# A graph kernel with two residual layers: who issues ScalarE's window loads and when, one bias as a matrix product, half-size copies in the sort

## The chip, the core and the metric

The kernel runs on one core of a Trainium2 chip. The metric is the device time of one execution in microseconds. Everything is float32. The core's engines run their own instruction streams and meet through semaphores: TensorE (PE in the profile), VectorE (DVE), ScalarE (ACT), GpSimd (POOL) and SyncE (SP). ACT, SP and POOL also issue DMAs; a register load or a DMA that one of them issues stands in the same instruction stream as its other work. ACTq and SPq are the instructions of those streams that use no data path.

## The reference

```python
# 100,000 nodes x 64 features; 50,000 edges (src, dst), attributes 50,000 x 32
seg_sum = segment_sum(edge_attr, src);  cnt = segment_sum(1, src)
seg_max = where(cnt > 0, segment_max(edge_attr, src), 0)
h = relu(concat([seg_sum, seg_max, seg_sum / max(cnt, 1), u[0]]) @ W1 + b1)
x = layernorm(x + h @ W2 + b2)                     # layer 0
aggr = segment_sum(x[dst], src)                    # layer 1
x = layernorm(x + relu(aggr @ W.T + b))
```

`layernorm` takes mean and variance over the 64 features, with no scale and no shift.

## The kernel before

**The sort.** The edges are sorted by `src` in SBUF, in a 128 x 512 array. VectorE compares and exchanges keys at a distance `d` with a minimum and a maximum over 128 x 256 keys (`exchange`, L1186 to L1197). Levels 10 to 16 also compare across partitions: the array is turned by TensorE into the PSUM banks `p_turn`, ScalarE copies it to SBUF (`KT[0]` or `K[0]`, L751, 14 copies of 128 x 512), and VectorE goes on from there. These steps follow one another: turn, copy, exchange, turn.

**Layer 0** runs over 98 groups of 512 sorted edges, two to a step. GpSimd gathers a group's edge rows with four indirect DMAs (`l0_gather`, L655), VectorE makes running sums and maxima, TensorE multiplies, VectorE adds the bias (`l0_delta`, L1352), and GpSimd scatters the group's rows into `delta_table` with four indirect DMAs (`l0_scatter`, L659). GpSimd first gathers `AHEAD = 4` groups, waits for indices and for the table's first fill, and then alternates gather of group g + 4 and scatter of group g. Between the steps, finished tiles of 2048 nodes are normed and stored to `x1_table` and, multiplied by W, to `xw_table`. What is not done by the last step is done in a loop of "left" tiles (`left_tile`, L1473 on VectorE; L576 and L577 on SyncE load a tile, L882 to L906 on ScalarE). VectorE lets that loop begin after it has waited for `x1_out`, the landing of all earlier `x1_table` stores, and increments `left_dve`, on which SyncE's first two loads wait.

**Layer 1** first makes `edge_rows`: GpSimd gathers `xw_table` rows by `dst`, 1024 sorted edges in eight indirect DMAs, and stores them with their node numbers (`l1_keep`, L717). It does this 49 times and waits for nobody but its own stores. At the same time 49 tiles of 2048 nodes (16 blocks of 128) are worked off. The sorted rows of a block lie together, so each block loads one window of 128 rows of 65 numbers from its first row on (`win`, 32.5 KB, at a row number read from `starts` into a register at L433 just before). A tile's windows may be loaded when `rows_out` shows that enough of `edge_rows` is stored (`need`) and when the products of the tile two before it are done (`g_psum`), as there are two `win` buffers. SyncE loads nine of a tile's windows (L596) and ScalarE seven (L919). With them in place, for tile t:

- VectorE: `l1_rel` (L1540) turns node numbers into lanes, and `l1_hot` (L1547) builds the 0/1 matrices, in two halves.
- TensorE: `add_rows` (L1111) multiplies them with the windows into PSUM `gp[t % 2]`, 32 passes a tile.
- VectorE: `l1_bias` (L1555) adds b to each half, from PSUM to `gz`; ScalarE: `l1_relu` (L926) on each half.
- VectorE: `l1_mean` (L1560, L1564), `l1_centre` (L1568 adds `x1_in`, L1573 subtracts the mean); ScalarE: `l1_square` (L930); VectorE: `l1_variance` (L1577); ScalarE: `l1_deviation` (L934, the root); VectorE: `l1_scale` (L1583, L1587); ScalarE: `l1_store` (L938).

The order is written out by hand. VectorE's iteration t is: rel(t+1), hot(t+1, lower half), bias(t, lower), hot(t+1, upper), bias(t, upper), variance(t-1), mean(t), scale(t-1), centre(t). ScalarE's iteration t is: two window loads for tile t+2, relu of the lower half, one load, relu of the upper half, two loads, deviation(t-1), store(t-1), square(t), then the opening of tile t+3 (`windows_open`, L909: wait for `g_psum`, load `need`, wait for `rows_out`) and its first two loads. SyncE's iteration t is: nine windows of tile t, then `x1_in` of tile t (L599), which waits for z of tile t-2.

## Time and profile before

| | us |
|---|---|
| three executions | 1844.37, 1853.14, 1854.11 (median 1853.14) |
| the profiled execution | 1841.47 |
| its span | 1839.7 |
| VectorE busy | 1367.7 (74%) |
| GpSimd busy | 1199.6 (65%) |
| TensorE busy | 1059.5 (58%) |
| ScalarE busy | 666.7 (36%) |

The profiled execution is 11.7 us below the median. Its stages in the slices of the page: the sort up to about 170 us, layer 0 up to about 1230 us, layer 1 after it. TensorE's granted clock is full in the sort and 0.5 (1.2 GHz) in all of layer 1. In the timeline view a row gives the start, the duration, the engine, the line and the operation, and in brackets how long the engine sat idle before it and what ended that; several equal instructions can be one row (x4).

### The profile page before, as it was taken

How to read it: one execution, taken by the hardware profiler on the slowest of the kernel's cores; microseconds unless marked ns; L12 is line 12 of the kernel's file. 1: busy time of each engine (PE TensorE's matmuls, PEld its weight loads, DVE VectorE, ACT ScalarE, POOL GpSimd, SP SyncE). 2: the span in 40 equal slices, each digit the busy share in tenths (PEclk: the TensorE clock that was granted, in tenths of full speed). 3: DMA queues.
4: the chain of work that ended last, by engine and by line, in shares of the span. 5: the costliest groups of instructions: out<-in, count | busy, mean ns of one | idle time of the engine just before them, and what ended most of it. 6: DMA issues, size and time to landing. Idle time of an engine off the chain costs nothing. (4 is left out here: it accounts for less than half of the span.)

```text
span 1839.7 us, 21047 instructions
## 1 busy us (share of the span) xinstructions
PE 1059.5 (58%) x4207; PEld 853.2 (46%) x4207; DVE 1367.7 (74%) x2252; ACT 666.7 (36%) x1430; POOL 1199.6 (65%) x1301
## 2 busy tenths in 40 slices
PE   0111557667666776676667666622566666666663
PEld 0010335445444554454445544521566666666663
DVE  9468666776677667766776677654799999999897
ACT  0000135555555555555555555420122222222222
POOL 0002677777777777777777777617777777777750
PEclk9999997665665656666655666565555555555555
DMA  5564456445544554455445544533677777777773
GB/s 111 159 260 175 160 152 207 137 142 153 165 136 141 156 164 136 141 158 162 136 142 159 160 139 144 182 108 73 164 192 203 195 189 194 199 195 193 189 177 94
DMA packets 226118, 296.38 MB, mean 161 GB/s; under 512 B 146667, under 2 KB 146963, under 8 KB 225772
## 3 DMA queue, kind: packets, MB, share of 16 engines
q1 hardware_dynamic: 118847, 174.20, 30.3%
q0 software_dynamic: 42336, 54.31, 13.8%
q10 hardware_dynamic: 64788, 66.40, 11.0%
q14 instruction: 113, 0.92, 0.2%
q8 instruction: 34, 0.56, 0.1%
HBM read 157.73 MB, written 137.01 MB: 160 GB/s over the span
## 5 line engine op out<-in xcount | busy, mean ns | idle before, releaser
L655 POOL DMA_INDIRECT ring<-edge_pairs,pair_idx x392 | 377.8, 964 | 176.3 <-issue 117.9
L655 POOL DMA_INDIRECT ring<-xw_table,dst_idx x392 | 373.1, 952 | 156.9 <-issue 115.0
L659 POOL DMA_INDIRECT delta_table<-ring,row_idx x392 | 384.7, 981 | 131.6 <-issue 114.2
L1046 PE MATMUL wide<-feats,w 96*128 96x512 f32 x196 | 192.0, 1081 | 267.7 <-DVE feats L1344 267.7
L787 ACT ACTIVATE wide<-pair_tile,xneg 128x64 f32<-128x64 f32 x720 | 178.3, 299 | 211.5 <-DVE xneg L1359 205.7
L1111 PE MATMUL wide<-pair_tile 128*128 128x64 f32 x800 | 177.2, 423 | 118.3 <-DVE pair_tile L1547 118.3
L1111 PEld LDWEIGHTS wide<-pair_tile 128*128 128x128 f32 x800 | 172.5, 332 | 124.0 <-DVE pair_tile L1547 124.0
L1111 PE MATMUL feat_banks<-pair_tile 128*128 128x64 f32 x768 | 170.1, 423 | 103.2 <-DVE pair_tile L1547 103.2
L1053 PEld LDWEIGHTS p_rows<-w,hidden_ring 128*128 128x128 f32 x784 | 193.0, 330 | 50.6 <-issue 50.6
L1111 PEld LDWEIGHTS feat_banks<-pair_tile 128*128 128x128 f32 x768 | 165.6, 332 | 107.7 <-DVE pair_tile L1547 107.7
L1046 PEld LDWEIGHTS wide<-feats,w 96*128 96x128 f32 x196 | 46.0, 292 | 352.9 <-DVE feats L1344 352.9
L1053 PE MATMUL p_rows<-w,hidden_ring 128*128 128x64 f32 x784 | 185.9, 432 | 0.0
L1069 PE MATMUL wide<-w_two,pair_tile 128*128 128x128 f32 x784 | 157.0, 382 | 17.3 <-ACT pair_tile L807 16.9
L1069 PEld LDWEIGHTS wide<-w_two,pair_tile 128*128 128x128 f32 x784 | 149.1, 293 | 32.7 <-ACT pair_tile L807 31.6
L926 ACT ACTIVATE p_rows<-pair_tile 128x512 f32<-128x512 f32 x98 | 58.9, 601 | 225.0 <-DVE pair_tile L1555 116.7
L1315 DVE TENSOR_TENSOR wrong<-ring,node_at 128x4 f32<-128x4 f32 x98 | 16.1, 164 | 155.2 <-DMA ring<-edge_pairs,pair_idx 112.8
L1339 DVE TENSOR_TENSOR_SCAN feats<-floor_ring,feats,feat_banks 32x512 f32<-32x512 f32 x98 | 124.4, 1269 | 3.2
L1336 DVE TENSOR_TENSOR_SCAN feats<-same_b,feats,feat_banks 32x512 f32<-32x512 f32 x98 | 123.8, 1263 | 3.4 <-DMA floor_ring<-flags 2.4
L930 ACT ACTIVATE pair_tile<-pair_tile 128x1024 f32<-128x1024 f32 x49 | 51.8, 1056 | 196.4 <-DVE pair_tile L1573 196.4
L1547 DVE TENSOR_TENSOR pair_tile<-wide,pair_tile 128x1024 f32<-128x1024 f32 x98 | 119.4, 1219 | 1.7
L1039 PE MATMUL feat_banks<-ident,ring 128*32 128x128 f32 x392 | 85.9, 363 | 52.1 <-DVE ring L1320 50.4
L826 ACT ACT_TABLE_LOAD x47 | 60.3, 1283 | 136.3 <-issue 136.3
(251 smaller groups left out, 1709.6 us busy)
## 6 DMA issues: line engine op xcount, KB each, us to landing
delta_table<-c_tile SPq DMA_DIRECT2D x49, 512.0 KB, 2.7
pair_tile<-delta_table SPq DMA_DIRECT2D x49, 512.0 KB, 5.7
x_table<-pair_tile ACTq DMA_DIRECT2D x49, 512.0 KB, 4.6
pair_tile<-x_table SPq DMA_DIRECT2D x49, 512.0 KB
pair_tile<-in_x SPq DMA_DIRECT2D x48, 512.0 KB, 4.5
xw_table<-pair_tile SPq DMA_DIRECT2D x44, 512.0 KB, 2.8
pair_tile<-edge_rows SPq DMA_DIRECT2D x441, 32.5 KB
edge_rows<-ring POOLq DMA_DIRECT2D x49, 260.0 KB
```

The source lines that it names most:

```text
L655: pool.indirect_dma_start(out=target, out_offset=None, in_=table, in_offset=bass.IndirectOffsetOnAxis(ap=at, axis=0)).then_inc(ready, 16)
L659: pool.indirect_dma_start(out=table, in_=source, in_offset=None, out_offset=bass.IndirectOffsetOnAxis(ap=at, axis=0)).then_inc(ready, 16)
L787: ins = act.activation(xc_p[:, k, :], x_in[at][:, c, :], ACT.Identity, bias=xneg[:, c:c + 1])
L826: act.activation(std_warm[:], eps[:], ACT.Sqrt)
L1039: ins = pe.transpose(p_feat[n][0:EFEAT, t:COLS:TILES], pairs[g % RP][:, t, 0:EFEAT], ident[:])
L1046: pe.matmul(hid_p, w1[:], feats[n][:], start=True, stop=True).then_inc(hid_psum, 1)
L1053: ins = pe.matmul(p_rows[:, n, t, :], hidden[n][:, t:COLS:TILES], w2[:], start=True, stop=True)
L1069: ins = pe.matmul(x_banks[:, h, k_in * P:(k_in + 1) * P], xt[:, h, k_in * P:(k_in + 1) * P], w_two[:], start=True, stop=True)
L1111: ins = pe.matmul(gp[t % 2][:, c, :], hot[t % 2][:, c, :], win[t % 2][:, c, 0:FEAT], start=True, stop=True)
L1336: dve.tensor_tensor_scan(feats[n][0:EFEAT, :], same_b[at][0:EFEAT, :], p_feat[n][0:EFEAT, :], feats[1 - n][0:EFEAT, COLS - 1:COLS], ALU.mu ...
L1339: dve.tensor_tensor_scan(feats[n][EFEAT:2 * EFEAT, :], floor_b[at][:], p_feat[n][0:EFEAT, :], feats[1 - n][EFEAT:2 * EFEAT, COLS - 1:COLS] ...
L1547: dve.tensor_tensor(hot[t % 2][:, rows, :], rel[:, rows].unsqueeze(2).broadcast_to([P, TROWS // 2, P]), lanes[:, rows, :], ALU.is_equal).t ...
```

## The change

- **Sort.** ScalarE copies only the upper keys of each pair at the first distance of a phase (128 x 256); VectorE takes the lower keys of that first exchange straight from PSUM.
- **Layer 0.** GpSimd gathers six groups instead of four before its waits; the gathers of groups 4 and 5 in the loop fall away. The order after them is as before.
- **Left tiles.** VectorE increments `left_dve` once the last `x1` is computed (`x1_ready`); the wait for `x1_out` moves ahead of the write of `x1` inside the loop. SyncE and ScalarE read `done` and `left` earlier.
- **Windows.** ScalarE takes blocks 0 to 6 of a tile and SyncE 7 to 15 (before: 9 to 15 and 0 to 8). ScalarE waits for `need_low`, made from the start of block 6, and SyncE for `need`, from block 15.
- **ScalarE's order** in iteration t: relu lower, relu upper, deviation(t-1), opening of tile t+2 and all seven loads, store(t-1), square(t).
- **SyncE** loads `x1_in` of tile t-1 after the windows of tile t.
- **Bias.** For the lower half TensorE first writes b into the PSUM bank (`ones_row` 1 x 128 times `b_row` 1 x 512), the products add to it, and ScalarE's relu reads PSUM. VectorE keeps only the upper half's bias.

```diff
             for n in range(2 * (LEVELS - ROW_LEVELS)):
                 act.wait_ge(turned, n + 1)
                 to = KT[0] if n % 2 == 0 else K[0]
-                act.activation(to[:], p_turn[n % 2], ACT.Copy).then_inc(untangled, 1)
+                d = 2 ** (ROW_LEVELS - 1) if n % 2 else 2 ** (n // 2)
+                act.activation(upper_of(to[:], d), upper_of(p_turn[n % 2], d), ACT.Copy).then_inc(untangled, 1)
...
+EARLY = 6
-            for g in range(AHEAD):
+            for g in range(EARLY):
                 l0_gather(g)
-                if g + AHEAD < GROUPS:
+                if EARLY <= g + AHEAD < GROUPS:
                     l0_gather(g + AHEAD)
                 l0_scatter(g)
...
-            dve.wait_ge(x1_out, 16 * (PLAN - FIRST))
+            dve.wait_ge(x1_ready, TURNED)
             dve.sem_inc(left_dve, LD)
...
-                for first in range(0, SP_WINDOWS, BATCH):
+                for first in range(ACT_WINDOWS, TROWS, BATCH):
...
-                if t >= 2:
-                    sp.wait_ge(z_ready, t - 1)
-                sp.dma_start(x1_in[t % 2], ...)
+                if t >= 1:
+                    l1_x1(t - 1)
...
             for t in range(2):
                 windows_open(t)
                 windows(t, 0, ACT_WINDOWS)
-            windows_open(2)
-            windows(2, 0, 2)
             for t in range(STEPS):
-                if t + 2 < STEPS:
-                    windows(t + 2, 2, 4)
                 l1_relu(t, 0)
-                if t + 2 < STEPS:
-                    windows(t + 2, 4, 5)
                 l1_relu(t, 1)
-                if t + 2 < STEPS:
-                    windows(t + 2, 5, ACT_WINDOWS)
                 if t >= 1:
                     l1_deviation(t - 1)
+                if t + 2 < STEPS:
+                    windows_open(t + 2)
+                    windows(t + 2, 0, ACT_WINDOWS)
+                if t >= 1:
                     l1_store(t - 1)
                 l1_square(t)
-                if t + 3 < STEPS:
-                    windows_open(t + 3)
-                    windows(t + 3, 0, 2)
...
             def add_rows(t, h):
                 pe.wait_ge(hot_ready, 2 * t + h + 1)
...
+                if h == 0:
+                    pe.matmul(gp[t % 2][:, 0:HALF_ROWS, :].rearrange("p c f -> p (c f)"), ones_row[:], b_row[:],
+                              start=True, stop=False)
...
                 if t < STEPS:
-                    l1_bias(t, 0)
+                    l1_bias(t)
                 if t + 1 < STEPS:
                     l1_hot(t + 1, 1)
-                if t < STEPS:
-                    l1_bias(t, 1)
```

## Rows read from the trace of the kernel before

**Rows 1.** The page: span, and shares of the chain by line.

```profile
span 1839.7 us, 21047 instructions
...
ACTq L919 7%; ACTq L433 3%; DVE pair_tile L1573 3%; DVE pair_tile L1568 3%; DVE c_tile L1587 2%; DVE z_out L1587 2%; ACT p_rows L926 1%; POOL ring L655 1%; ACT zstd L934 1%; ACT pair_tile L930 1%; DVE wide L1583 1%; ACTq L912 0%; DMA pair_t
```

**Rows 2.** Timeline of one tile's iteration in layer 1.

```profile
1500.89 0.18 DVE L1540 TENSOR_SCALAR wide<-pair_tile 128x16 f32<-128x16 f32 x1
...
1502.07 2.80 ACTq L919 DMA_DIRECT2D pair_tile<-edge_rows  x4
...
1502.38 7.09 PE L1111 MATMUL wide<-pair_tile 128*128 128x64 f32 x32 [3.70 <-DVE pair_tile L1547]
...
1503.97 0.68 DVE L1555 TENSOR_TENSOR pair_tile<-feat_banks,b_b 128x512 f32<-128x512 f32 x1
...
1504.57 1.21 DVE L1577 TENSOR_REDUCE zvar<-pair_tile 128x16 f32<-128x1024 f32 x1
...
1506.30 1.15 ACTq L919 DMA_DIRECT2D pair_tile<-edge_rows  x2
1506.48 1.23 DVE L1560 TENSOR_REDUCE gsum<-p_rows 128x16 f32<-128x1024 f32 x1 [0.71 <-ACT p_rows L926]
...
1511.65 0.18 DVE L1540 TENSOR_SCALAR wide<-pair_tile 128x16 f32<-128x16 f32 x1
```

**Rows 3.** The chain, in order of time: start, duration, what (ScalarE's square and loads).

```profile
1501.00 0.29 ACT pair_tile L930
...
1502.07 0.37 ACTq L919
...
1502.89 0.34 ACTq L919
```

**Rows 4.** All rel instructions of layer 1, by line; then one of them.

```profile
L1540 DVE TENSOR_SCALAR wide<-pair_tile x49: 178/180/191, 1269.3 to 1807.6; 128x16 f32<-128x16 f32 x49
```

```profile
1301.42 0.19 DVE L1540 TENSOR_SCALAR wide<-pair_tile 128x16 f32<-128x16 f32 x1 [0.25 <-DMA pair_tile<-edge_rows]
```

**Rows 5.** Timeline of two consecutive stores by GpSimd.

```profile
1506.87 0.75 POOL L717 DMA_DIRECT2D edge_rows<-ring  x1
...
1517.78 0.75 POOL L717 DMA_DIRECT2D edge_rows<-ring  x1
```

**Rows 6.** Timeline near the end: a variance and the root that waits for it.

```profile
1811.33 1.21 DVE L1577 TENSOR_REDUCE zvar<-pair_tile 128x16 f32<-128x1024 f32 x1
...
1812.57 0.31 ACT L934 ACTIVATE zstd<-zvar,eps 128x16 f32<-128x16 f32 x1 [0.52 <-DVE zvar L1577]
```

**Rows 7.** Timeline: SyncE's nine windows of a tile and the rel that waits for them.

```profile
1281.47 6.24 SPq L596 DMA_DIRECT2D pair_tile<-edge_rows  x9
...
1289.25 0.19 DVE L1540 TENSOR_SCALAR wide<-pair_tile 128x16 f32<-128x16 f32 x1 [17.37 <-DMA pair_tile<-edge_rows]
```

**Rows 8.** Timeline: the kernel's products with one row of weights, two of 392 columns.

```profile
1244.37 2.95 PE L1118 MATMUL wide<-floor_ring,ones_row 1*128 1x392 f32 x4 [16.99 <-DVE visit_count L1531]
```

**Rows 9.** Timeline: ScalarE's copies from PSUM by size; VectorE with a PSUM and an SBUF operand.

```profile
152.51 0.60 ACT L751 ACTIVATE KT<-wide 128x512 f32<-128x512 f32 x1 [8.88 <-PE wide L993]
153.14 0.42 DVE L1191 TENSOR_TENSOR KT<-KT 128x256 f32<-128x256 f32 x1 [1.83 <-ACT KT L751]
...
170.10 0.50 ACT L758 ACTIVATE pair_idx<-wide 128x392 int32<-128x392 f32 x1 [9.62 <-PE wide L1001]
...
224.38 0.42 DVE L1352 TENSOR_TENSOR ring<-p_rows,b_b 128x256 f32<-128x256 f32 x1 [3.89 <-PE p_rows L1053]
```

**Rows 10.** Timeline: the first instruction of the scatters of groups 0 and 2.

```profile
204.39 0.99 POOL L659 DMA_INDIRECT delta_table<-ring,row_idx  x1 [7.35 <-DVE ring L1352]
...
225.36 1.00 POOL L659 DMA_INDIRECT delta_table<-ring,row_idx  x1 [0.30 <-issue]
```

**Rows 11.** Timeline: the last planned tile, then the first left tile's load and use.

```profile
1191.21 1.22 DVE L1391 TENSOR_TENSOR pair_tile<-pair_tile,wide 128x1024 f32<-128x1024 f32 x1
...
1199.65 0.38 SPq L576 DMA_DIRECT2D pair_tile<-delta_table  x1
...
1204.85 1.23 DVE L1478 TENSOR_TENSOR pair_tile<-pair_tile 128x1024 f32<-128x1024 f32 x1 [12.41 <-DMA pair_tile<-in_x]
```

More of the change, by code:

```diff
@@ L561, in _ @@
                     l0_tile(s)
+            done = sp.value_load(plan[0:1, PLAN:PLAN + 1], min_val=0, max_val=STEPS - 2)
+            left = sp.value_load(plan[0:1, PLAN + 1:PLAN + 2], min_val=1, max_val=STEPS - 1)
             sp.wait_ge(y_ready, 2 * (TURNED - 1))
@@ L570, in _ @@
             sp.wait_ge(y_ready, 2 * TURNED)
-            done = sp.value_load(plan[0:1, PLAN:PLAN + 1], min_val=0, max_val=STEPS - 2)
-            left = sp.value_load(plan[0:1, PLAN + 1:PLAN + 2], min_val=1, max_val=STEPS - 1)
             with sp.Fori(0, left) as i:
@@ L864, in _ @@
             act.wait_ge(plan_ready, 1)
+            done = act.value_load(plan[0:1, PLAN:PLAN + 1], min_val=0, max_val=STEPS - 2)
+            left = act.value_load(plan[0:1, PLAN + 1:PLAN + 2], min_val=1, max_val=STEPS - 1)
             for s in range(FIRST, PLAN):
@@ L890, in left_finish @@
                 act.wait_ge(left_dve, (i + 1) * LD + L_DONE)
-            done = act.value_load(plan[0:1, PLAN:PLAN + 1], min_val=0, max_val=STEPS - 2)
-            left = act.value_load(plan[0:1, PLAN + 1:PLAN + 2], min_val=1, max_val=STEPS - 1)
             turns_keep(TURNED - 1)
@@ L916, in windows @@
             def windows(t, first, last):
-                for c in range(SP_WINDOWS + first, SP_WINDOWS + last):
+                for c in range(first, last):
                     row = first_row(act, t, c)
@@ L1107, in add_rows @@
                 pe.wait_ge(hot_ready, 2 * t + h + 1)
-                if t >= 2:
-                    pe.wait_ge(gz_ready, 2 * (t - 2) + h + 1)
+                if t >= 2 and h == 0:
+                    pe.wait_ge(gr_ready, 2 * (t - 2) + 1)
+                elif t >= 2:
+                    pe.wait_ge(gz_ready, t - 1)
+                if h == 0:
+                    pe.matmul(gp[t % 2][:, 0:HALF_ROWS, :].rearrange("p c f -> p (c f)"), ones_row[:], b_row[:],
+                              start=True, stop=False)
                 for c in range(h * HALF_ROWS, (h + 1) * HALF_ROWS):
-                    ins = pe.matmul(gp[t % 2][:, c, :], hot[t % 2][:, c, :], win[t % 2][:, c, 0:FEAT], start=True, stop=True)
+                    ins = pe.matmul(gp[t % 2][:, c, :], hot[t % 2][:, c, :], win[t % 2][:, c, 0:FEAT], start=h == 1,
+                                    stop=h == 1 or c == HALF_ROWS - 1)
                 ins.then_inc(g_psum, 1)
@@ L1189, in exchange @@
                 left, right = a[:, :, 0, :], a[:, :, 1, :]
+                if lower_keys is not None:
+                    left = lower_keys.rearrange("p (a t d) -> p a t d", t=2, d=dist)[:, :, 0, :]
                 back = slice(None, None, -1) if mirrored and dist > 1 else slice(None)
@@ L1241, in _ @@
                 for d in range(ROW_LEVELS - 1, -1, -1):
-                    cur = exchange(K, cur, 2 ** d, ends_phase=sort_done if d == 0 and level == LEVELS else None)
+                    cur = exchange(K, cur, 2 ** d, ends_phase=sort_done if d == 0 and level == LEVELS else None,
+                                   lower_keys=p_turn[1] if d == ROW_LEVELS - 1 else None)
             dve.wait_ge(sort_done, 1)
@@ L1519, in _ @@
             dve.wait_ge(starts_in, 16)
+            then(dve.tensor_scalar(need_s[:], starts[0:1, ACT_WINDOWS - 1:BLOCKS:TROWS], float(P + STEP_ROWS - 1), None, ALU.add))
+            then(dve.tensor_scalar(need_low[:], need_s[:], 10, 4, ALU.logical_shift_right, ALU.logical_shift_left))
             then(dve.tensor_scalar(need_s[:], starts[0:1, TROWS - 1:BLOCKS:TROWS], float(P + STEP_ROWS - 1), None, ALU.add))
```

37 lines of the change are left out of this document (26 added, 11 removed).

## The prediction, made before the changed kernel was run

> **What bounds the kernel now.** I read the page first, for where the chain that ended last runs: its largest entries are ScalarE's window loads (L919) and the register loads ahead of them (L433), 7% and 3% of the span [rows 1], though ScalarE is the least busy engine. So its instruction order matters, not its work. Then the timeline of one tile in layer 1 [rows 2]. VectorE starts a tile with rel; from one rel to the next are 10.76 us here (1500.89 to 1511.65). It stands still only before gsum, 0.71 us, because the upper half's relu came late: ScalarE had four loads to issue after its square (1502.07, 2.80 us) before it reached the lower relu. The chain view shows what a load costs ScalarE's stream: from one DMA to the next 0.82 us (1502.07 to 1502.89), and 1.07 us from dispatch of the square to the first DMA, for the opening and the first register load [rows 3]. Over the stage, the third rel is at 1301.42 and the last, the 49th, at 1807.6: 46 tiles in 506.2 us, 11.0 us each [rows 4].
>
> GpSimd, which makes `edge_rows`, needs 10.91 us a step (1506.87 to 1517.78) and waits for nobody [rows 5]. So two bounds lie almost on each other in layer 1: the loop of ScalarE and VectorE at 11.0 us, and GpSimd at 10.91. A faster loop alone can gain next to nothing there; a slower one is paid in full, 46 times.
>
> **The change, part by part.**
>
> **Sort.** ScalarE's 14 copies lie on the path: turn, copy, exchange. A copy from PSUM takes 0.60 us for 512 columns and 0.50 for 392 [rows 9], so 0.10 for 120 columns, and for 256 columns 0.60 - 0.21 = 0.39. Gain 14 x 0.21 = 2.9 us. VectorE's first minimum and maximum now have one operand in PSUM. The row with a PSUM operand of this size takes 0.42 us, like the exchange from SBUF [rows 9]; cost 0. Strides inside PSUM could slow the copies: bounds 1 to 3.5 us. All of layer 0 starts from the sorted keys, so it all moves.
> The Trainium skill speaks against this edit (VectorE: DVE Perf Modes, "The TRN2 errata"): it gives VectorE a fixed part of 120 cycles with a PSUM source against 58 with SBUF at 0.96 GHz. By it the two first operations of a phase would each lose about 0.065 us, an estimate from that page of 1.8 us in all, and the sort would gain 1.1 us. The two rows above differ by nothing, so the sum goes by them.
>
> **Six groups early.** GpSimd stood idle 7.35 us before its first scatter [rows 10], so the two groups' gathers fill that, and scatter 1 can follow scatter 0. But scatter 2 waits for VectorE's delta of group 2, which ends at 224.38 + 0.42 [rows 9], and that depends on VectorE, not on GpSimd's lead. Before, scatter 2 began at 225.36 [rows 10]. The stall moves there; the gain is 0.3 us, at most 5 if delta 2 came earlier too.
>
> **Left tiles.** The last planned x1 is done at 1191.21 + 1.22 = 1192.43; SyncE's first load went out at 1199.65 and was used at 1204.85 [rows 11], so issue to use is 5.2 us. Without the wait for the store the loads go out about 0.8 us after 1192.43, 6.4 us earlier. But they then share the DMA engines with two 512 KB stores that ScalarE issues in those same microseconds. I take half, 3.2 us; bounds 1.5 and 6.4. The wait for x1_out is now ahead of a write some 7 us later, by when the store has landed. Reading `done` and `left` early hides under waits: 0.
> Ahead of layer 1, then: 2.9 + 0.3 + 3.2 = 6.4 us gained, and layer 1 begins with GpSimd's gathers, which move with it.
>
> **Bias by a product.** VectorE loses one bias: from it to the next instruction are 1504.57 - 1503.97 = 0.60 us [rows 2]. The 0.71 us stall before gsum goes as well, because both relus now come before any load. VectorE's own loop would be 10.76 - 0.60 - 0.71 = 9.45 us. TensorE gets a product of 512 columns with one row of weights. Two of 392 took 2.95 us at this clock [rows 8], so one of 512 takes 2.95 / 2 x 512 / 392 = 1.93 us; a tile takes TensorE 7.09 + 1.93 = 9.0 us from the first hot. That fits under any loop of 9.5 us or more, and the products are used a whole iteration later. Cost 0; were the loop 9.45 us, it would just become the next thing to wait for.
>
> **SyncE.** Its windows of tile t+2 need TensorE's products of tile t and no longer stand behind `x1_in` and its wait for z. They need about 2 us of register loads, 6.24 us of issue and then landing. I can read the landing: the last of nine DMAs begins 0.34 us before the end of 1281.47 + 6.24, at 1287.37, and the rel that waited for it starts at 1289.25 [rows 7], 1.88 us. From rel(t): 1.5 to TensorE, 9.0, 2, 5.9, 1.9 = 20.3 us for two tiles, 10.2 a tile. Not the bound. `x1_in` comes one tile later in the stream but still about 8 us before centre(t) reads it.
>
> **ScalarE's order: the term that decides.** Before, the seven loads for tile t+2 are all issued when the x2 row of 1506.30 ends, 6.6 us after rel(t+1) at 1500.89 [rows 2]. Now they stand behind deviation(t-1). Take rel(t+1) as zero. Variance(t-1) started at 3.68 (1504.57) with two biases ahead of it, so now at 3.08. The root starts 1.24 us after its variance (1811.33 to 1812.57) [rows 6]: 4.32. The opening and the first register load: 1.07 [rows 3], first DMA at 5.39. Six more at 0.82: the seventh begins at 10.31. It lands 1.5 to 1.9 us later (1.88 on SyncE's queue; ScalarE's is not shown waiting, take 1.7): 12.0 us. Rel(t+2) needs all sixteen windows, so it cannot start before that. This is a loop: rel, hot, bias, hot, variance, root, seven loads, landing, rel. Its length is 12.0 us, against 11.0 now and against VectorE's 9.45. The own need of the low blocks doesn't help, since the loads are not waiting for `edge_rows` but for their turn in the stream. Store(t-1) and square(t) come after the loads, square at about 11.1 to 12.2; variance(t) wants it 3 us after the next rel, so that is covered.
> Bounds for the loop: 11.7 (landing 1.5, spacing 0.81) and 12.5 (landing 2.0 and the odd 0.3 us that a register load takes longer).
> The Trainium skill says of DMAs issued from SP and ACT (Perfetto Trace Analysis, "DMA Instruction — HWDGE") that the profiler's slice ends when the sequencer is free, and the data's movement is not in it. That is why the landing is read here from who waited for it and not from the 0.34 us rows.
>
> **The sum.** Layer 1: 46 x (12.0 - 11.0) = 552.0 - 506.2 = +45.8 us. The last two iterations have no loads behind them; each loses one bias, -1.2. Ahead of it -6.4. Together +38.2. On the profiled execution 1841.5 + 38.2 = 1879.7. That execution lies 11.7 us below the median of the three runs, 1853.1; on the median it is 1891.3. I say 1891.
>
> **Rivals.**
> (a) The loads stay hidden, and GpSimd is the bound. Then the loop is 10.91 us [rows 5]: 46 x 0.09 = 4 us gained in layer 1, with 6.4 and 1.2: 12 us faster, 1841. For it: VectorE loses 1.3 us of work and stall, and the low need opens the loads sooner. Against it: the seventh load begins at 10.3 us by rows that repeat in every tile. It decides where the landed seventh load comes before 10.9.
> (b) In between: the loads come closer together when nothing lies between them (0.70 instead of 0.82 apart), and land in 1.5. Loop 11.1 us: +5 - 7.6, no change, 1850.
> (c) Slower than forecast: seven loads in a row, SyncE's nine and the 512 KB of `x1_in` in flight at once stretch the landing to 2.8 us, loop 13: 46 x 2 - 7.6 = +84, 1937.
> The side on which my forecast ends is the slow one, so (a) is the rival of the other side: one mechanism, at the wait of rel for its windows.
>
> **Chances.** Forecast (loop 11.7 to 12.5, 1877 to 1914) 0.66; (a) 0.14; (b), from 11.0 to 11.6, 0.11; (c), over 12.5, 0.09. The range takes the forecast, most of (b) and the near part of (c): 1852 to 1918. A measurement of this kernel tells about 0.5%, 9 us, from no change. Faster by more: 0.13; within: 0.09; slower by more: 0.78.
>
> **What would show it.** In the changed profile: rel (L1540) in layer 1 idle in front of nearly every tile, released by the DMA of the windows; the distance between rels about 12 us; the seven loads as one row of about 5.2 us beginning 5.4 us after rel; no idle time before gsum; GpSimd ahead of the rest, ending about 6 us earlier than before. The sort: copies of about 0.39 us. It is wrong if rel has no wait and the distance is 10.9 (a), or if the seven loads' row is clearly shorter than 5.2 us (b).

## The result, and the profile of the changed kernel

The changed kernel takes 1918.5 us in the median, the kernel before 1852.9 beside it: ratio 1.0364, interval [1.0339, 1.0389]. It is slower, as forecast, but by 65.6 us in the median where about 38 were forecast, half a microsecond above the upper end of the range. The profiled execution took 1917.9 us against 1841.5, 76.4 us more; the terms below are compared with that. Part of the 76.4 is the profiled execution of the kernel before, which lies 11.7 us under its median, while that of the changed kernel lies 0.6 us under.

The page of the changed kernel: the span, the chain by engine and by line, and the rel instruction (now L1565) and bias product (L1123) among the costliest groups.

```profile
span 1916.0 us, 21151 instructions
...
POOL 13%; issue 7%; ACTq 5%; DVE 4%; DMA 4%; ACT 0%; POOLq 0%
...
L1565 DVE TENSOR_SCALAR wide<-pair_tile 128x16 f32<-128x16 f32 x49 | 9.2, 189 | 183.9 <-DMA pair_tile<-edge_rows 183.9
...
L1123 PE MATMUL wide<-b_row,ones_row 1*128 1x512 f32 x50 | 51.7, 1136 | 110.9 <-DVE pair_tile L1572 110.9
```

VectorE stands idle 183.9 us ahead of its 49 rels, all of it until a window's DMA. Before, only 4 of the 49 rels had such a wait, 25.2 us in all. That the chain names GpSimd first (13%) misleads. Its GpSimd part ends at 1621 us, where it goes over to ScalarE's wait for `rows_out` because a store of `edge_rows` happened to land just then. That wait took 0.02 us, and GpSimd had issued 35 stores when the 29th tile was opened. After the fourth tile no wait for `rows_out` on either queue exceeds 0.1 us. GpSimd issues its last DMA at 1775.9 us, and the nine rels from 1785.8 us on are still 12.39 us apart. One tile's iteration, from one rel to the next (timeline: start, duration, engine, line, idle time before in brackets; it answers to [rows 2]):

```profile
1503.85 0.19 DVE L1565 TENSOR_SCALAR wide<-pair_tile 128x16 f32<-128x16 f32 x1 [3.45 <-DMA pair_tile<-edge_rows]
...
1505.35 2.07 PE L1123 MATMUL wide<-b_row,ones_row 1*128 1x512 f32 x2 [3.96 <-DVE pair_tile L1572]
...
1506.94 1.21 DVE L1602 TENSOR_REDUCE zvar<-pair_tile 128x16 f32<-128x1024 f32 x1
...
1508.07 1.21 DVE L1585 TENSOR_REDUCE gsum<-p_rows 128x16 f32<-128x1024 f32 x1
...
1508.18 0.31 ACT L951 ACTIVATE zstd<-zvar,eps 128x16 f32<-128x16 f32 x1 [1.65 <-DVE zvar L1602]
1509.25 5.67 ACTq L932 DMA_DIRECT2D pair_tile<-edge_rows  x7
...
1510.29 0.42 SPq L596 DMA_DIRECT2D pair_tile<-x_table  x1
...
1514.96 0.44 ACTq L955 DMA_DIRECT2D out<-c_tile  x1
...
1516.74 0.19 DVE L1565 TENSOR_SCALAR wide<-pair_tile 128x16 f32<-128x16 f32 x1 [3.44 <-DMA pair_tile<-edge_rows]
```

This is the predicted loop: root 4.33 us after rel, first load at 5.40, seven loads in a row, their landing, rel; gsum has no idle time left. The last load begins 0.34 us before the row's end, at 1514.58, and the next rel starts 2.16 us later. The tile takes 12.89 us. The third, fourth and last rel:

```profile
1294.23 0.19 DVE L1565 TENSOR_SCALAR wide<-pair_tile 128x16 f32<-128x16 f32 x1 [5.02 <-DMA pair_tile<-edge_rows]
...
1312.65 0.19 DVE L1565 TENSOR_SCALAR wide<-pair_tile 128x16 f32<-128x16 f32 x1 [8.97 <-DMA pair_tile<-edge_rows]
...
1885.19 0.19 DVE L1565 TENSOR_SCALAR wide<-pair_tile 128x16 f32<-128x16 f32 x1 [3.92 <-DMA pair_tile<-edge_rows]
```

From the fourth to the last are 45 tiles in 572.5 us: 12.72 us each. The step from the third to the fourth is 18.4 us. Ahead of layer 1, the sort's copy and exchange (answer to [rows 9]) and the last planned and first left tile (answer to [rows 11]):

```profile
148.67 0.38 ACT L764 ACTIVATE KT<-wide 128x256 f32<-128x256 f32 x1 [8.88 <-PE wide L1003]
149.09 0.42 DVE L1209 TENSOR_TENSOR KT<-wide,KT 128x256 f32<-128x256 f32 x1 [1.62 <-ACT KT L764]
149.43 0.41 DVE L1210 TENSOR_TENSOR KT<-KT,wide 128x256 f32<-128x256 f32 x1
149.87 0.42 DVE L1209 TENSOR_TENSOR KT<-KT 128x256 f32<-128x256 f32 x1
...
1188.03 1.22 DVE L1413 TENSOR_TENSOR pair_tile<-pair_tile,wide 128x1024 f32<-128x1024 f32 x1
1189.49 0.37 SPq L583 DMA_DIRECT2D pair_tile<-delta_table  x1
...
1198.46 1.23 DVE L1500 TENSOR_TENSOR pair_tile<-pair_tile 128x1024 f32<-128x1024 f32 x1 [9.21 <-DMA pair_tile<-in_x]
```

The left tile's sum comes 6.4 us earlier than before: 3.2 from what lies ahead, 3.2 from the earlier load.

### The profile page after: what moved, and what is told of

Read it like the earlier page. It is cut to its first block and busy times, and to the rows that moved or that the text cites. A ratio compares the mean times of both kernels' runs of the same rounds, so it can differ in the third digit from the quotient of the medians.

```text
span 1916.0 us, 21151 instructions
## 1 busy us (share of the span) xinstructions
PE 1154.4 (60%) x4305; PEld 878.8 (46%) x4305; DVE 1338.3 (70%) x2206; ACT 658.4 (34%) x1430; POOL 1200.8 (63%) x1301
## 5 line engine op out<-in xcount | busy, mean ns | idle before, releaser
L1056 PE MATMUL wide<-feats,w 96*128 96x512 f32 x196 | 187.4, 1056 | 273.2 <-DVE feats L1366 273.2
L1079 PE MATMUL wide<-w_two,pair_tile 128*128 128x128 f32 x784 | 157.5, 383 | 12.1 <-ACT pair_tile L820 11.7
L1565 DVE TENSOR_SCALAR wide<-pair_tile 128x16 f32<-128x16 f32 x49 | 9.2, 189 | 183.9 <-DMA pair_tile<-edge_rows 183.9
L1123 PE MATMUL wide<-b_row,ones_row 1*128 1x512 f32 x50 | 51.7, 1136 | 110.9 <-DVE pair_tile L1572 110.9
## 6 DMA issues: line engine op xcount, KB each, us to landing
pair_tile<-edge_rows SPq DMA_DIRECT2D x441, 32.5 KB
```

The source lines that it names most:

```text
L1056: pe.matmul(hid_p, w1[:], feats[n][:], start=True, stop=True).then_inc(hid_psum, 1)
L1079: ins = pe.matmul(x_banks[:, h, k_in * P:(k_in + 1) * P], xt[:, h, k_in * P:(k_in + 1) * P], w_two[:], start=True, stop=True)
```

## The experiments

Theory: layer 1's loop is as long as ScalarE's stream, root, opening, seven loads, and the landing of the last; the landing is long because the windows move together with other transfers, the 512 KB of `x1_in` first. (What they share, the DMA engines, a queue or the memory, no run here tells apart.) Rivals: another part of the change costs (the product on TensorE, SyncE's order), or the amount of window data sets the loop, whatever the order. "Loop" is the mean from the fourth rel to the last; "landing" the mean from the start of ScalarE's last load of a tile to the next rel; where rel waits for something else, SyncE's last window for instance, that wait is in it. Each ratio is to the kernel before, run beside it. Loops and landings are of one profiled execution each.

```
kernel                              median  ratio   interval          loop   landing
before                              1852.9                            10.94
changed                             1918.5  1.0364  [1.0339, 1.0389]  12.72  2.23
e1_old_order                        1859.4  1.0059  [1.0041, 1.0077]  11.40
e2_order_alone                      1972.4  1.0687  [1.0642, 1.0732]  13.78  2.71
e3_no_x1_in                         1898.7  1.0284  [1.0242, 1.0326]  12.37  1.89
e4_four_loads                       1912.0  1.0358  [1.0316, 1.0400]  12.60
e5_loads_spread                     1846.6  0.9992  [0.9972, 1.0012]  11.16
e6_six_loads                        1922.5  1.0417  [1.0375, 1.0459]  12.80  3.11
e7_old_order_no_product             1846.1  1.0005  [0.9984, 1.0026]  11.14
e8_block_rows_late                  1918.4  1.0388  [1.0346, 1.0430]  12.92  2.34
e9_six_no_x1_in                     1863.7  1.0077  [1.0058, 1.0097]  11.57  1.91
e10_spread_no_product               1857.2  1.0038  [1.0026, 1.0050]  11.39  3.00
e11_rows_read_first                 1879.2  1.0148  [1.0130, 1.0167]  12.04  4.34
e12_rows_first_no_product           1869.6  1.0101  [1.0081, 1.0121]  11.71  3.36
e14_head_alone                      1840.0  0.9952  [0.9931, 0.9973]  11.12
e15_x1_in_first                     1954.2  1.0549  [1.0522, 1.0577]  13.72  3.22
e16_rows_first_x1_first             1835.8  0.9925  [0.9907, 0.9943]  10.97  3.28
e17_rows_first_x1_first_no_product  1839.0  0.9933  [0.9915, 0.9951]  11.03  2.72
```

### The order undone, and the order alone

e1 puts the loads of the changed kernel back where they were:

```diff
+            windows_open(2)
+            windows(2, 0, 2)
             for t in range(STEPS):
+                if t + 2 < STEPS:
+                    windows(t + 2, 2, 4)
                 l1_relu(t, 0)
+                if t + 2 < STEPS:
+                    windows(t + 2, 4, 5)
                 l1_relu(t, 1)
+                if t + 2 < STEPS:
+                    windows(t + 2, 5, ACT_WINDOWS)
...
-                    windows_open(t + 2)
-                    windows(t + 2, 0, ACT_WINDOWS)
...
                 l1_square(t)
+                if t + 3 < STEPS:
+                    windows_open(t + 3)
+                    windows(t + 3, 0, 2)
```

> The changed kernel with ScalarE's window loads put back at the places they have before the change (two ahead of the relus, two, one and two between relus and deviation); the sort, the left tiles, the low need, the bias product and SyncE's order stay as changed. Theory: the run of seven loads behind the root is the whole loss. Then rel no longer waits for windows in most tiles, GpSimd's 10.9 us a tile is the bound again, the loop falls from 12.7 to about 10.9 us, 46 x 1.8 = 83 us less than the changed kernel, and the 6 us gained ahead of layer 1 stay: about 5 to 10 us under the kernel before. Rival: another part of the change (the bias product on TensorE, SyncE's windows ahead of x1_in) is what costs; then the time stays within 20 us of the changed kernel's 1918 us.

e2 gives the kernel before the new order and nothing else:

```diff
-            windows_open(2)
-            windows(2, 0, 2)
             for t in range(STEPS):
-                if t + 2 < STEPS:
-                    windows(t + 2, 2, 4)
                 l1_relu(t, 0)
-                if t + 2 < STEPS:
-                    windows(t + 2, 4, 5)
                 l1_relu(t, 1)
-                if t + 2 < STEPS:
-                    windows(t + 2, 5, ACT_WINDOWS)
                 if t >= 1:
                     l1_deviation(t - 1)
+                if t + 2 < STEPS:
+                    windows_open(t + 2)
+                    windows(t + 2, 0, ACT_WINDOWS)
...
                 l1_square(t)
-                if t + 3 < STEPS:
-                    windows_open(t + 3)
-                    windows(t + 3, 0, 2)
```

> The kernel before with one thing changed: ScalarE issues its seven window loads in one run behind the root. VectorE still does two biases, so root is at 4.9 us after rel instead of 4.3. Theory: the loop is root, 1.1, six spacings of 0.84, landing 2.2: 13.3 us, 46 x 2.3 = 106 us slower than the kernel before, about 1955 us. Rival (the seven loads cost only together with SyncE's new order, whose nine loads meet them): landing stays 1.7 and the loop at 12.7 or less, under 1935 us.

Undoing the order takes 59 us off the median, and the order alone adds over 120. So the order is the cause, shown from both sides. Both sizes missed. e2's loop is 13.78 us, not 13.3: its landing is 2.71. In it SyncE still issues `x1_in` as soon as z allows, about 9 us after rel, and ScalarE's last loads meet it. e1's loop is 11.40, not 10.9. Of the 0.46 us a tile above the 10.94 of before, about 0.2 need no cause in the change: e14 below, whose layer 1 is that of the kernel before, has 11.12, and the 11.7 us by which the profiled execution of the kernel before is fast would be 0.26 us a tile. The rest, about 0.3, is something else in layer 1. One tile of e1 (timeline):

```profile
1502.64 1.06 ACT L947 ACTIVATE pair_tile<-pair_tile 128x1024 f32<-128x1024 f32 x1 [3.98 <-DVE pair_tile L1605]
...
1504.52 2.74 ACTq L932 DMA_DIRECT2D pair_tile<-edge_rows  x4
...
1507.37 0.58 ACT L943 ACTIVATE p_rows<-feat_banks 128x512 f32<-128x512 f32 x1 [3.67 <-issue]
...
1508.92 1.23 DVE L1592 TENSOR_REDUCE gsum<-p_rows 128x16 f32<-128x1024 f32 x1 [2.11 <-ACT p_rows L943]
```

From the square to the first load are 1.88 us; before they were 1.07 [rows 2, 3]. The instruction in between that grew is the register load of the need (1.09 us in this tile, 0.28 before), in the view of that line (minimum/median/maximum in ns), here for ScalarE and SyncE:

```profile
L925 ACTq TENSOR_LOAD <-need_low x49: 274/521/1274, 1231.7 to 1811.6; - x49
```

```profile
L602 SPq TENSOR_LOAD <-need x49: 262/1052/1719, 1231.7 to 1810.9; - x49
```

In the changed kernel the medians are 0.278 and 0.268 us, in the kernel before 0.277 and 0.553. e7 tests the cause by undoing the product in e1:

```diff
-                if h == 0:
-                    pe.matmul(gp[t % 2][:, 0:HALF_ROWS, :].rearrange("p c f -> p (c f)"), ones_row[:], b_row[:],
-                              start=True, stop=False)
...
-                    l1_bias(t)
+                    l1_bias(t, 0)
...
+                if t < STEPS:
+                    l1_bias(t, 1)
```

> e1_old_order with the bias product undone too: both biases on VectorE, none on TensorE. Left of the change are the sort, the left tiles, the low need and SyncE's order. Theory (the loop of 11.4 us in e1_old_order comes from the product: the products end 2.3 us later, so that SyncE's opening begins at the same time as ScalarE's and the register loads that read the need take 0.58 us on ScalarE instead of 0.28): the need's register load is back at 0.28 us, the loop at 10.9 us, 20 us less than e1_old_order, about 1838. Rival (SyncE's windows ahead of x1_in cause it): stays at 1855 to 1860 with register loads of over 0.5 us.

```profile
L925 ACTq TENSOR_LOAD <-need_low x49: 273/278/757, 1231.1 to 1799.1; - x49
```

The register load is back at 0.28 us and 13 us are gone from the median. The loop is 11.14, that of e14, but the kernel only equals the one before, where 1838 was expected; e14 is faster by half a per cent, and what takes that here is not shown. The product therefore costs 0.26 us a tile in the old order. That it does so through the register loads fits these rows; why they take longer when the two queues read at about the same time is not shown.

### What stretches the landing

e3 leaves `x1_in` out from the third tile on:

```diff
                 if t >= 2:
                     sp.wait_ge(z_ready, t - 1)
+                    sp.sem_inc(x1_back[t % 2], 16)
+                    return
```

> The changed kernel without the loads of x1_in from the third tile on (512 KB each; their semaphore is counted up instead, so layer 1's first input is stale: the part left out is the reading back of x1). Theory A: the windows land late (2.23 us after the last load's start instead of 1.7) because x1_in shares the DMA engines with them: the landing falls to about 1.7, the loop from 12.7 to 12.2, 20 to 25 us less than the changed kernel. Theory B: the landing is set by ScalarE's own seven loads and SyncE's nine, whatever else moves: no difference over 5 us.

Landing 1.89 instead of 2.23, loop 0.35 shorter, 20 us less: theory A. Of the step of 0.53 us from the assumed 1.7 to 2.23, `x1_in` is 0.34; the other 0.19 are not, and 1.89 is in effect the 1.88 that SyncE's windows had before [rows 7].

GpSimd's gathers and stores are the other traffic. No run takes them out, but they end at about 1776 us, ahead of the last tiles. In the changed kernel the landing is 2.29 us in the mean of the 36 rels up to then and 2.00 in the nine after it; in e3 it is 1.91 and then 1.76. With neither `x1_in` nor GpSimd's transfers the assumed 1.7 would nearly have been right. These are readings of the early and the late part of one execution each, not an experiment.

e6 takes one load from ScalarE, e4 three:

```diff
-SP_WINDOWS = 9
-BATCH = 3
+SP_WINDOWS = 10
+BATCH = 5
```

> The changed kernel with ten of the sixteen loads on SyncE, in two batches of five, and six on ScalarE. Theory (ScalarE's chain is one spacing shorter for each load taken out, until SyncE's is the longer one): the last load begins at 9.65 us after rel, loop 11.9 us, 46 x 0.84 = 38 us less than the changed kernel, 1880 us; SyncE's last load begins about 7.8 us after rel and stays covered. Rival (with four loads the time hardly fell, 1912 us: the loop is not ScalarE's issue but the movement of all sixteen windows): within 8 us of the changed kernel, over 1910 us.

```diff
-SP_WINDOWS = 9
+SP_WINDOWS = 12
```

> The changed kernel with twelve of the sixteen window loads on SyncE and four on ScalarE (before: nine and seven). Theory (each load behind the root is one spacing of the loop): ScalarE's chain loses 3 x 0.84 = 2.5 us and would be 10.2 us; SyncE's own loop, about 10.2 us a tile with nine loads, grows by about 3 x 0.7 / 2 = 1 us to 11.2 us and becomes the bound. Loop 11.2 us: 46 x 1.5 = 69 us less than the changed kernel, about 1850. Rival (the loop is set by the amount of window data in flight, not by the issue): no change, since all sixteen windows are still loaded.

Both missed widely, and e4's rival seemed right. e6's timeline says otherwise:

```profile
1514.00 0.19 DVE L1565 TENSOR_SCALAR wide<-pair_tile 128x16 f32<-128x16 f32 x1 [3.77 <-DMA pair_tile<-edge_rows]
...
1519.41 4.74 ACTq L932 DMA_DIRECT2D pair_tile<-edge_rows  x6
1521.43 0.45 SPq L596 DMA_DIRECT2D pair_tile<-x_table  x1
1527.39 0.19 DVE L1565 TENSOR_SCALAR wide<-pair_tile 128x16 f32<-128x16 f32 x1 [3.94 <-DMA pair_tile<-edge_rows]
```

ScalarE's last load begins at 1523.8 and rel starts 3.6 us later. `x1_in` is issued 7.4 us after rel (6.4 in the tile of the changed kernel above), behind ten windows instead of nine, while ScalarE's last load goes out 0.8 us earlier. The idea is that its data now moves with ScalarE's last loads instead of the middle ones. e9 is e6 without it:

```diff
+                    sp.sem_inc(x1_back[t % 2], 16)
+                    return
```

> e6_six_loads without the loads of x1_in from the third tile on (their semaphore is counted up instead; the part left out is the reading back of x1). In e6_six_loads the last window load goes out 0.8 us earlier than in the changed kernel, and the time did not fall. Theory (its last two loads now meet the 512 KB of x1_in, which SyncE issues a microsecond later behind ten windows, and need 2.4 us instead of 1.6): without x1_in the landing is about 1.9 us in all, as in e3_no_x1_in, and the loop 5.46 + 4.1 + 1.9 = 11.5 us against 12.8: about 46 x 1.3 = 60 us less than e6_six_loads, 1860 us. Rival (SyncE's ten loads and their longer way through TensorE set that loop): under 20 us less.

```profile
1507.01 0.19 DVE L1567 TENSOR_SCALAR wide<-pair_tile 128x16 f32<-128x16 f32 x1 [1.94 <-DMA pair_tile<-edge_rows]
...
1512.43 5.28 ACTq L934 DMA_DIRECT2D pair_tile<-edge_rows  x6
1519.57 0.19 DVE L1567 TENSOR_SCALAR wide<-pair_tile 128x16 f32<-128x16 f32 x1 [3.11 <-DMA pair_tile<-edge_rows]
```

59 us less where 60 were expected, loop 11.57, landing 1.91 (in the mean; the tile shown is a longer one). Against e3 (seven loads, no `x1_in`) the one load less is worth 0.80 us a tile: this is the price of a load in the stream, which e6 had earned and given back to `x1_in`. e4 is another case: its rels come 9.9 to 16.1 us apart, its SyncE issues the last window 9.2 us after rel on average, and the chain of its page names SyncE's queue with 13% and TensorE with 8%. There SyncE's loop over two tiles is the bound, at 12.6 and not the expected 11.2.

e15 moves `x1_in` ahead of SyncE's windows instead of leaving it out:

```diff
                 if t >= 2:
                     sp.wait_ge(g_psum, 2 * (t - 1))
+                if t >= 1:
+                    l1_x1(t - 1)
                 stored = sp.value_load(need[0:1, t:t + 1], min_val=16, max_val=16 * STEPS)
...
-                if t >= 1:
-                    l1_x1(t - 1)
```

> The changed kernel with SyncE's load of x1_in for the tile before put ahead of its nine window loads instead of behind them; nothing left out. It then goes out at about 0 to 0.5 us after rel instead of 6.7 and is through before ScalarE's first load at 5.4. Theory (x1_in meeting ScalarE's loads stretches their landing): landing falls from 2.23 to about 1.9 us as it did without x1_in, loop 12.4: about 15 us less, 1900 to 1905 us. Rival (the amount of data counts, not its place): no change within 5 us.

It is the slowest but one, and my expectation misplaced the transfer:

```profile
1508.37 0.19 DVE L1565 TENSOR_SCALAR wide<-pair_tile 128x16 f32<-128x16 f32 x1 [5.65 <-DMA pair_tile<-edge_rows]
...
1511.87 7.09 PE L1126 MATMUL feat_banks<-pair_tile 128*128 128x64 f32 x32
...
1513.99 5.18 ACTq L932 DMA_DIRECT2D pair_tile<-edge_rows  x7
...
1518.99 0.34 SPq L596 DMA_DIRECT2D pair_tile<-x_table  x1
...
1521.04 0.19 DVE L1565 TENSOR_SCALAR wide<-pair_tile 128x16 f32<-128x16 f32 x1 [3.06 <-DMA pair_tile<-edge_rows]
```

SyncE waits for the products, which end at 1518.96, 10.6 us after rel and not at the next rel. That is where ScalarE's last load goes out (1518.83). Landing 3.22 on average, loop 13.7. Again the loop is 5.46 + 5.03 + landing: in e3, the changed kernel and e15 only the last term differs, with `x1_in` absent, 6.7 and 10.6 us after rel.

### Shortening the stream

e5 spreads the seven loads; e10 is e5 without the product, by the same edit as e7:

```diff
                 l1_relu(t, 0)
+                if t + 2 < STEPS:
+                    windows_open(t + 2)
+                    windows(t + 2, 0, 2)
                 l1_relu(t, 1)
+                if t + 2 < STEPS:
+                    windows(t + 2, 2, 4)
                 if t >= 1:
                     l1_deviation(t - 1)
                 if t + 2 < STEPS:
-                    windows_open(t + 2)
-                    windows(t + 2, 0, ACT_WINDOWS)
+                    windows(t + 2, 4, ACT_WINDOWS)
```

> The changed kernel with ScalarE's seven loads in three places: two behind the lower relu, two behind the upper, three behind the root. Each stretch fits beside VectorE's work, the last load begins about 7.0 us after rel and would be landed by 9.2. Theory (the loop is the stream order of ScalarE and nothing else): rel waits no longer, VectorE's own 9.45 us a tile and GpSimd's 10.9 set the pace, GpSimd's last step is at 1767 us and the end follows it by about 45 us: 1810 to 1830 us, faster than both kernels. Rival (opening so early stalls ScalarE on products that end late, as in e1_old_order where the loop stayed 11.4): 1850 to 1870 us.

> e5_loads_spread with the bias product undone: two biases on VectorE, none on TensorE; the loads in three places. In e5_loads_spread the end was set by the loop over two tiles hot, products, SyncE's windows, landing, rel: 11.5 us a tile, 2.07 us of it the bias product every second tile. Theory: without the product that loop is about 10.5 us, VectorE's own 10.1 us is covered, and the last rel comes earlier than 1800 us: about 1825 to 1835 us, some 15 us faster than the kernel before. Rival (ScalarE's loads or GpSimd at 10.9 us hold it all the same): 1840 to 1850 us, no gain over e5_loads_spread.

e5 takes 72 us off the changed kernel, the same time as before to 0.2%; the hoped-for 1810 to 1830 missed. Its rel still waits 111.2 us for windows over 38 tiles. The chain of its page names GpSimd first, with 16% of the span, but after the fourth tile neither queue waits over 0.1 us for GpSimd's rows; from 1700 us on the chain runs through windows and products, and SyncE's window is the last to go out in 34 of 45 tiles. e10, expected at 1825 to 1835, missed too and is slower than e5 by 10 us: with two biases the relus come later, and with them ScalarE's last load, 8.4 us after rel instead of 6.8. The product that cost 13 us in the old order gains 10 here.

e11 moves the opening and the register loads out of the run, and e12 is e11 without the product:

```diff
+                if t + 2 < STEPS:
+                    windows_open(t + 2)
+                    rows_7 = [first_row(act, t + 2, c) for c in range(ACT_WINDOWS)]
                 l1_relu(t, 0)
...
-                    windows_open(t + 2)
-                    windows(t + 2, 0, ACT_WINDOWS)
+                    for c, row in enumerate(rows_7):
+                        act.dma_start(win[t % 2][:, c, :], edge_rows[bass.ds(row, P), :]).then_inc(win_in[t % 2], 16)
```

> The changed kernel with ScalarE's opening and its seven register loads moved ahead of the lower relu; behind the root stand only the seven DMAs. Theory (a load's place in the stream costs 0.84 us, of which 0.35 are the DMA and the rest the register load and its arithmetic; both are serial in the loop): first DMA 0.1 us after the root instead of 1.1, spacing about 0.5 us instead of 0.84, the last begins at 4.4 + 3.0 = 7.4 us after rel instead of 10.5. ScalarE's loop would be 9.6 us; then SyncE's two-tile loop of 11.4 us is the bound: about 1850 to 1858 us. Rival (the DMA engines, not the issue, limit how fast seven windows of 32.5 KB come in): the last load lands as late as before, time over 1890 us.

> e11_rows_read_first with the bias product undone. Theory (SyncE's loop through the bias product is the last bound of e11_rows_read_first): the products end 2 us earlier, the loop falls to about 10.5 us, the time to 1820 to 1835 us, under both kernels. Rival (VectorE with both biases and the root at 5 us after rel gives the product's gain back): within 5 us of e11_rows_read_first.

```profile
1498.39 0.19 DVE L1568 TENSOR_SCALAR wide<-pair_tile 128x16 f32<-128x16 f32 x1 [3.20 <-DMA pair_tile<-edge_rows]
1502.73 0.31 ACT L951 ACTIVATE zstd<-zvar,eps 128x16 f32<-128x16 f32 x1 [1.66 <-DVE zvar L1605]
1502.87 3.34 ACTq L971 DMA_DIRECT2D pair_tile<-edge_rows  x7
1504.69 0.42 SPq L596 DMA_DIRECT2D pair_tile<-x_table  x1
1506.25 0.44 ACTq L955 DMA_DIRECT2D out<-z_out  x1
...
1510.66 0.19 DVE L1568 TENSOR_SCALAR wide<-pair_tile 128x16 f32<-128x16 f32 x1 [2.81 <-DMA pair_tile<-edge_rows]
```

Spacing 0.50 us (3.00 over six), as expected, but 39 us gained instead of 60 or more: the loads go out 2.8 us earlier in the mean and land 2.1 us slower. In these rows `x1_in` and the 512 KB store of the output go out 1.8 and 3.4 us after the first of them. e12, expected at 1820 to 1835, gains only 10 more. e16 and e17 are these two with `x1_in` ahead of SyncE's windows, the edit of e15:

> e11_rows_read_first (1879 us, landing 4.3 us) with x1_in ahead of SyncE's windows too. Theory: the seven loads between 4.5 and 7.7 us after rel no longer meet x1_in, landing 2.0 to 2.5 us, ScalarE's loop at 9.7 to 10.2 and so covered; SyncE's loop over two tiles is the bound at 11.0 to 11.4: 1830 to 1855 us. Rival (the landing is long because ScalarE's and SyncE's loads and the gathers share the engines): landing over 3.5 us, 1870 us or more.

> e12_rows_first_no_product (1870 us, landing 3.4 us) with x1_in ahead of SyncE's windows. Theory: as for e16_rows_first_x1_first, and the products end 2 us earlier, so the two-tile loop is 10.3 to 10.8: 1815 to 1835 us, under both kernels. Rival: VectorE's longer tile and a landing of over 3 us hold it at 1860 us.

```profile
1503.30 0.19 DVE L1568 TENSOR_SCALAR wide<-pair_tile 128x16 f32<-128x16 f32 x1 [1.62 <-DMA pair_tile<-edge_rows]
...
1506.80 7.09 PE L1129 MATMUL feat_banks<-pair_tile 128*128 128x64 f32 x32
...
1513.92 0.34 SPq L596 DMA_DIRECT2D pair_tile<-x_table  x1
...
1515.98 6.23 SPq L610 DMA_DIRECT2D pair_tile<-edge_rows  x9
...
1525.07 0.19 DVE L1568 TENSOR_SCALAR wide<-pair_tile 128x16 f32<-128x16 f32 x1 [1.92 <-DMA pair_tile<-edge_rows]
```

e16 beats both kernels: 0.9925 [0.9907, 0.9943]. The edit that cost 36 us in the changed kernel gains 43 here. The loads are out by 8 us after rel, so `x1_in`, issued when the products end at 10.6, no longer meets the last of them. What is left is SyncE's loop: in these rows rel, products to 1513.89, `x1_in`, two microseconds of registers, nine windows, landing, rel two tiles later, 21.8 us or 10.9 a tile. The 3.28 us in the table are not ScalarE's landing alone: in 25 of the 45 tiles SyncE's window is the last to go out. In the other 20 rel follows ScalarE's last load by 2.2 us in the mean, as expected (2.0 to 2.5). e17, expected at 1815 to 1835, differs from e16 by about their spread and gains nothing over it.

### Two one-off terms

e14 keeps the sort, the early groups and the left tiles, and has layer 1 of the kernel before. To the edits of e1 and e7 it adds these:

```diff
-                for first in range(ACT_WINDOWS, TROWS, BATCH):
+                for first in range(0, SP_WINDOWS, BATCH):
...
-                if t >= 1:
-                    l1_x1(t - 1)
+                if t >= 2:
+                    sp.wait_ge(z_ready, t - 1)
+                sp.dma_start(x1_in[t % 2], x1_table[tile_rows(t), :].rearrange("(p c) f -> p c f", p=P)).then_inc(x1_back[t % 2], 16)
...
-                stored = act.value_load(need_low[0:1, t:t + 1], min_val=16, max_val=16 * STEPS)
+                stored = act.value_load(need[0:1, t:t + 1], min_val=16, max_val=16 * STEPS)
...
-                for c in range(first, last):
+                for c in range(SP_WINDOWS + first, SP_WINDOWS + last):
```

> The parts of the change that act ahead of layer 1 alone (the sort's copies, six groups early, the left tiles), with layer 1 as in the kernel before: its order, its need, both biases on VectorE, x1_in behind its own windows. Theory: the 6 to 7 us that the first gathers of layer 1 begin earlier stay to the end, since all of layer 1 follows: 0.996 of the kernel before, 1842 to 1845 us beside its 1850. Rival: layer 1 waits for something that does not move (ratio 1.000).

Ratio 0.9952 [0.9931, 0.9973]: real on their own, worth half a per cent. Set against this and not against the kernel before, e16's layer 1 is no gain clear of noise: 0.9925 [0.9907, 0.9943]. For the fourth tile's 18.4 us step (14.1 before) I suspected SyncE's scattered store of `block_rows` (L613), which goes out right behind GpSimd's store:

```profile
1292.68 0.76 POOL L729 DMA_DIRECT2D edge_rows<-ring  x1
```

```profile
1293.37 0.58 SPq L613 DMA_DIRECT2D block_rows<-ring  x1
1302.88 1.16 SPq L608 DMA_DIRECT2D pair_tile<-edge_rows  x2
```

```diff
-                if t == 2:
+                if t == 6:
                     sp.wait_ge(counted, 1)
```

> The changed kernel with SyncE's scattered store of block_rows (784 pieces of four bytes) moved from behind the third tile's windows to behind the seventh's. Theory (it goes out right behind GpSimd's store of the sixth piece of edge_rows and stretches that store's landing, so that the fourth tile's windows start 5 to 6 us late): the step from the third rel to the fourth falls from 18.4 to about 13 us, 5 us less in all, unless the seventh tile is hit in its stead. Rival (the step is long for the lack of rows from GpSimd): the step stays 18.4 us and the time as it is.

```profile
1335.54 0.19 DVE L1565 TENSOR_SCALAR wide<-pair_tile 128x16 f32<-128x16 f32 x1 [3.50 <-DMA pair_tile<-edge_rows]
1342.70 0.58 SPq L613 DMA_DIRECT2D block_rows<-ring  x1
1353.37 0.19 DVE L1565 TENSOR_SCALAR wide<-pair_tile 128x16 f32<-128x16 f32 x1 [8.38 <-DMA pair_tile<-edge_rows]
```

The store delays the tile that it falls on, here by 5 us (17.83 between these rels). The old place loses only 2.3 of its 18.4 us, and the time stays. So this transfer explains part of the long step. The rest is visible in the same traces: it is a wait for rows. In the changed kernel SyncE stands 6.5 us at its wait for `rows_out`, until 1301.8, so GpSimd's store of 1292.68 took 9.1 us to land. In e8, without the scattered store behind it, it took 5.1 us and SyncE waits 4.0; in e3, e6 and e11, whose step is 13.3 to 14.9, SyncE waits at most 1.1 us. e14, with the layer 1 of before, has the long step (17.9) and the long wait (6.3) too. Why this one store lands so much later in some runs than in others is open.

## Why the prediction was right in kind and short in size

**Bound, order, mechanism.** Right. The order of ScalarE's loads costs what the change loses (e1, e2), rel waits for windows in every tile, and the root and first load stand where the prediction put them: 4.34 and 5.45 us after rel in the mean, forecast 4.32 and 5.39. Rival (a) fell: the seventh load begins at 10.49 us and cannot be hidden in 10.9. Rival (b) fell too: the spacing is not shorter in a run. Rival (c), the stretched landing, gave the right mechanism for the missing part, at half its price (2.2 and not 2.8 us). The loop of 12.72 us lies in its stretch, over 12.5, to which the prediction gave 0.09.

**The step that failed.** "It lands 1.5 to 1.9 us later (...take 1.7)." It lands 2.23 us later in the mean, from 1.6 to 3.4. The price was read where little else moved [rows 7]: from 1287 to 1289 us the DMA engines were 48% busy at 85 GB/s, and `x1_in` went out 0.4 us behind the last window, while in the changed kernel's tile above they were 83% busy at 272 GB/s from 1515 to 1517 us. The change puts ScalarE's loads close to `x1_in`, and only rival (c) asked what `x1_in` would meet there; the likeliest case did not. That is 0.53 x 45 = 24 us of the missing 38. e3 shows that 0.34 us of it is `x1_in`; the rest is the difference between 1.7 and the 1.89 that remains without it, and most of that goes when GpSimd has ended (1.76).

**Smaller terms.** The six spacings are 5.04 and not 4.92 us (5 us in all), the first load 0.06 later (3 us), the step to the fourth tile 18.4 and not 12.0 (6 us). Ahead of layer 1 the third rel comes 7.2 us earlier, forecast 6.4; the last two iterations gave the forecast 1.2. With the forecast: 38.2 + 24 + 5 + 3 + 6 - 1 = 75, measured 76.4.

**From the profiled execution to the median.** The prediction added the 11.7 us by which the kernel before was fast in its profile. The changed kernel's profile is only 0.6 us under its median, so the addition was not earned, and it hid nearly a third of the miss: 38 us on the profiled execution, 27 on the median. That the median lies only half a microsecond outside the range is this luck.

**Sort.** Copies 0.38 us, forecast 0.39. The exchange takes 0.42 and 0.41 us with one operand in PSUM and 0.42 with both in SBUF, so the sum's 0 for it held. The Trainium skill (VectorE: DVE Perf Modes, "The TRN2 errata") gives a PSUM source a larger fixed part, 120 cycles and not 58; by an estimate from that page's 0.96 GHz this is 0.065 us more for an operation. This trace does not agree, 0.42 and 0.41 us against 0.42, and the row decides.

**Six groups, left tiles.** Together with the sort they moved the left tile's sum by the forecast 6.4 us; 3.2 of it are the left tiles' own. The tenth is luck: the half in "I take half" came from no row. The first load went out 7.0 us earlier by the left tiles' change (forecast 6.4), and from issue to use it took 9.0 us instead of 5.2 (forecast 3.2 more, measured 3.8). Only e14 measures the three in the end's time, not each alone.

**Product.** A pair takes 2.07 us, forecast 1.93, and is hidden in the changed kernel, as forecast. That was luck of this order: in the old one it costs 13 us (e1, e7), in the spread one it gains 10 (e5, e10).

**SyncE.** Forecast 10.2 us a tile for its loop through TensorE. In the tiles of e16 shown above it is 10.9: 10.6 to the end of the products, 2.1, 5.9, and a landing of 3.2 us where 1.9 was taken. It is the same mis-sized term again. In the changed kernel this loop is covered, and the error cost nothing; it made the expectations of e4 and e5 too low. VectorE's own loop, forecast 9.45 us, is 9.37 in the tiles of e16 in which rel does not wait.

## What to carry to other kernels

When loads move in a stream, price two things: how many issue slots now stand in the loop (0.8 us each here with their register loads, 0.5 without), and which large transfers the loads will meet where they now stand. A landing time read in a quiet place is a lower end, not a value. A gain in issue can be given back whole in the landing (e6), so before the split or order of loads is tuned, place the big transfer; the same edit of its place was worth -43 us with one order and +36 with another.

## What was not expected of the hardware

- A 32.5 KB load took 1.9 us from the start of its issue to the waiting instruction with no 512 KB load ahead of it (e3, e9), and 1.76 once GpSimd had ended too (e3). With 512 KB going out in the same microseconds the last of seven took up to 3.4 us, and 4.3 in the mean where seven were issued 0.5 us apart (e11).
- A register load from SBUF on an issuing queue takes 0.27 us, but 1.05 in the median on SyncE and 0.52 on ScalarE in e1, where both queues open at about the same time; the cause is not shown.
- A store of 784 scattered pieces of four bytes held up the windows of the tile that it fell on by about 5 us (e8).
